# Expert tiles of two independent 128-row parts, with changed gates and a changed start of the last stage

### Which function is being tuned?

```python
xf = moe_in.reshape(N, D)                       # N = 4096, D = 256
probs = softmax(xf @ w_gate)
top_w, top_i = top_k(probs, 2)
top_w = top_w / top_w.sum(-1)
for e in range(8):
    gate_e = sum(where(top_i == e, top_w, 0))
    he = gelu(xf @ w1[e] + b1[e])               # 1024 hidden
    out = out + gate_e[:, None] * (he @ w2[e] + b2[e])
x = x_resid + out
...
x = x + cross_attention(layernorm(x), ctx)
x = x + silu_ffn(x)
```

### Which lines change?

An expert tile still has 256 rows, but in two parts of 128 rows, each with its own expert, weights and biases. A region's partial part then wastes at most 128 rows, and 36 tiles (72 parts) are always enough. Hidden products, Gelus, loads of rows and of b1 are made per part, and b2 is added where the output accumulator is emptied. The gate stage loses its b2 product, the transposes of the gates and its last step; the residual addition of batches 3 to 7 moves from GpSimd to VectorE; two batches instead of one are scattered in the expert stage. In the last stage the gathers of the first batch are issued first, and its sum, norm, split and transposes go by 128-row tiles; its first round is reordered.

```diff
-TE = 256
+TE = 128
+TR = 2 * TE
...
-TILES = CHOSEN * B * S // TE + E_N - 1
+TILES = -(-(CHOSEN * B * S // TE + E_N - 1) // 2)
+PARTS = 2 * TILES
...
+LATE = 2
...
             for k in STEPS:
                 if has(k + 2):
                     inverse(k + 2)
-                if has(k - 1) and k < B:
-                    scatter(k - 1, (0, 1))
-                if has(k + 2):
+                if 0 <= k + 2 < POOL_BASES:
                     base(k + 2)
-                if has(k - 1) and k < B:
-                    scatter(k - 1, (2, 3))
+                if 0 <= k - 1 < B - LATE:
+                    scatter(k - 1)
...
-            def add_b2(n):
-
-                dve.wait_ge(base_ready, n + 1)
-                for v in range(2):
-                    dve.wait_ge(v_ps, psV_count("b", n, v))
-                    dve.tensor_tensor(xall[:, n, 2 * v:2 * v + 2, :].rearrange("p t d -> p (t d)"), psV[v][:],
...
+            def base(n):
+
+                dve.tensor_tensor(xall[:, n], xres[n % 2][:], xall[:, n], ALU.add).then_inc(base_dve, 1)
...
-            for t in range(TT):
-                scatter_rows(pool, scr["xs"], slots, B - 1, t, last_rows, xs_out[(B - 1) % 4])
+            for n in range(B - LATE, B):
+                for t in range(TT):
+                    scatter_rows(pool, scr["xs"], slots, n, t, rows[n % 4], xs_out[n % 4])
...
                 for j in range(2):
                     fc = 2 * f + j
-                    n = 0
-                    for wp, xp in PRODUCTS:
-                        for d in range(DC):
-                            at = d * FF + fc * P
-                            last = pe.matmul(psH[f][:, j, :],
-                                             ew_to[:, ds(e, 1), 0, wp, at:at + P].rearrange("p o f -> p (o f)"),
-                                             xT[q][:, xp, d, :], start=n == 0, stop=n == len(PRODUCTS) * DC - 1)
-                            n += 1
+                    for h, e in enumerate(experts):
+                        part = slice(h * TE, (h + 1) * TE)
+                        n = 0
+                        for wp, xp in PRODUCTS:
+                            for d in range(DC):
+                                at = d * FF + fc * P
+                                last = pe.matmul(psH[f][:, j, part],
+                                                 ew_to[:, ds(e, 1), 0, wp, at:at + P].rearrange("p o f -> p (o f)"),
+                                                 xT[q][:, xp, d, part], start=n == 0,
+                                                 stop=n == len(PRODUCTS) * DC - 1)
+                                n += 1
...
-                    act.activation(hf[:, f, :], psH[f // 2][:, f % 2, :], ACT.Gelu_apprx_tanh, bias=b1[q][:, f:f + 1],
-                                   scale=1.0 / (WSCALE * XSCALE)).then_inc(h_free, 1)
+                    for h in range(2):
+                        part = slice(h * TE, (h + 1) * TE)
+                        last = act.activation(hf[:, f, part], psH[f // 2][:, f % 2, part], ACT.Gelu_apprx_tanh,
+                                              bias=b1[q][:, h, f:f + 1], scale=1.0 / (WSCALE * XSCALE))
+                    last.then_inc(h_free, 1)
...
-                dve.tensor_scalar(yo[q][:, 0, :], psY[0][:, 0:D], 1.0 / WSCALE, None, ALU.mult)
-                dve.tensor_scalar(yo[q][:, 1, :], psY[1][:, 0:D], 1.0 / WSCALE, None, ALU.mult)
+                dve.wait_ge(b2_in[q], (s - q) * 16 + 32)
+                for h in range(2):
+                    dve.scalar_tensor_tensor(out=yo[q][:, h, :], in0=psY[h][:, 0:D], scalar=1.0 / WSCALE,
+                                             in1=b2[q][:, h, :],
+                                             op0=ALU.mult, op1=ALU.add)
                 dve.drain().then_inc(y_free, 1)
...
+            dve.wait_ge(x_in[0], 16)
+            for t in range(TT):
+                dve.wait_ge(yg_first[t], 16 * CHOSEN)
+                for k in range(CHOSEN):
+                    link(dve.scalar_tensor_tensor(out=xin[0][:, t, :], in0=yg[0][:, t, k, :],
+                                                  scalar=gsel[:, k, t:t + 1], in1=xin[0][:, t, :], op0=ALU.mult,
+                                                  op1=ALU.add))
+                link(dve.bn_stats(stats[:, t, :], xin[0][:, t, :]))
```

More of the change, by code:

```diff
@@ L1247, in has, with psV_count @@
         return 0 <= n < B
[L1249 to L1257, removed]
+    STEPS = range(-3, B)
+    POOL_BASES = 3
+    def psV_count(n, v):
+        return 2 * n + v + 1
     with nc.Block(no_gpsimd_drain=True) as block:
@@ L1301, in base, with scatter @@
                 pool.wait_ge(y1_ready, n + 1)
[L1302 to L1309, removed]
+                pool.wait_ge(v_free, psV_count(n, 1))
+                pool.tensor_tensor(xall[:, n], xres[n % 2][:], xall[:, n], ALU.add).then_inc(base_pool, 1)
+            def scatter(n):
+                pool.wait_ge(z_ready, n + 1)
+                pool.wait_ge(slot_ready, n + 1)
+                for t in range(TT):
                     scatter_rows(pool, scr["xs"], slots, n, t, y[n % 4], xs_out[n % 4])
@@ L1384, in weights @@
                 link(dve.reciprocal(tot[:], tot[:]))
[L1385 to L1388, removed]
+                link(dve.tensor_tensor(gate[n % 2][:, :, 0, :], ex[:],
+                                       tot[:, :].unsqueeze(2).to_broadcast([P, TT, E_N]), ALU.mult))
             def places(n):
@@ L1423, in _ @@
                     offset(k + 2)
-                if has(k - 1):
-                    add_b2(k - 1)
                 if has(k):
                     weights(k)
+                if POOL_BASES <= k + 2 < B:
+                    base(k + 2)
+                if has(k):
                     places(k)
@@ L1442, in first_norm @@
                 if n >= 2:
-                    act.wait_ge(base_ready, n - 1)
+                    if n - 2 < POOL_BASES:
+                        act.wait_ge(base_pool, n - 1)
+                    else:
+                        act.wait_ge(base_dve, n - 1 - POOL_BASES)
                     act.wait_ge(z_ready, n - 1)
@@ L1521, in _ @@
                         last.then_inc(v_ps, 1)
-                n = k - 1
+                n = k
                 if has(n):
-                    pe.wait_ge(gates_ready, n + 1)
-                    pe.wait_ge(slot_ready, n + 1)
+                    pe.wait_ge(yT_ready, n + 1)
+                    if n >= 1:
+                        pe.wait_ge(l_free, n)
                     for t in range(TT):
-                        last = pe.transpose(psG[0:E_N, t * P:(t + 1) * P], gate[n % 2][:, t, 0, :], ident[:])
-                    last.then_inc(gT_ps, 1)
+                        for d in range(DC):
+                            last = pe.matmul(psL[:, t * E_N:(t + 1) * E_N], yT[:, d, t * P:(t + 1) * P], wg[:, d, :],
+                                             start=d == 0, stop=d == DC - 1)
+                    last.then_inc(l_ps, 1)
                 n = k + 3
@@ L1539, in _, with phase_experts @@
                     transposes(pe, psT, y[n % 4], ident[:]).then_inc(tr_ps, 1)
[L1540 to L1553, removed]
-                    for t in range(TT):
-                        for d in range(DC):
-                            last = pe.matmul(psL[:, t * E_N:(t + 1) * E_N], yT[:, d, t * P:(t + 1) * P], wg[:, d, :],
-                                             start=d == 0, stop=d == DC - 1)
-                    last.then_inc(l_ps, 1)
                 if has(k):
                     positions(k)
-def phase_experts(nc, c, scr, ew_to, ew_in, slots, hist, ones, xs_out, ys_tile, last_rows):
+def phase_experts(nc, c, scr, ew_to, ew_in, slots, hist, ones, xs_out, ys_tile, rows):
     moving = Arena(ys_tile)
     xt = [moving.take([P, 2, D]) for p in range(2)]
[L1567 to L1570, removed]
+    xf = [moving.take([P, DC, TR]) for p in range(2)]
+    hf = moving.take([P, FC, TR])
+    hl = [c.sb(f"hl{p}", [P, 2, FC, TR], F16) for p in range(2)]
+    xT = [c.sb(f"xT{p}", [P, 2, DC, TR], F16) for p in range(2)]
     yo = [c.sb(f"yo{p}", [P, 2, D]) for p in range(2)]
-    b1 = [c.sb(f"b1_{p}", [P, FC]) for p in range(2)]
+    b2 = [c.sb(f"b2_{p}", [P, 2, D]) for p in range(2)]
+    b1 = [c.sb(f"b1_{p}", [P, 2, FC]) for p in range(2)]
     NM = B * S // TE
-    grid_i, grid = c.sb("grid_i", [P, NM], I32), c.sb("grid", [P, NM])
-    tile_i, tile_f = c.sb("tile_i", [P, TILES], I32), c.sb("tile_f", [P, TILES])
+    grid, tile_f = c.sb("grid", [P, NM]), c.sb("tile_f", [P, PARTS])
     regions = c.sb("regions", [P, E_N])
@@ L1600, in phase_experts @@
                            "y_ps", "y_free"))
-    xt_in, y_out = ([c.sem(f"{n}{p}") for p in range(2)] for n in ("xt_in", "y_out"))
+    xt_in, b2_in, y_out = ([c.sem(f"{n}{p}") for p in range(2)] for n in ("xt_in", "b2_in", "y_out"))
     N_SET = 8
@@ L1607, in tiles @@
             body(s, s)
-        with eng.Fori(1, TILES // 2) as i:
+        with eng.Fori(1, (TILES - 1) // 2) as i:
```

(131 more changed lines are left out.)

130 lines of the change are left out of this document (57 added, 73 removed).

### What did one profiled run look like?

One profiled execution on the slowest core, in us unless ns is written; L12 is line 12 of the kernel. 1 busy time (PEld: TensorE's weight loads), 2 busy tenths in 40 slices (PEclk: granted clock), 3 DMA queues, 4 the chain that ended last, 5 costly groups with the idle time before them and its releaser, 6 DMA issues. The chain is left out here.

```text
span 1967.8 us, 40145 instructions
## 1 busy us (share of the span) xinstructions
PE 1731.6 (88%) x13889; PEld 1066.1 (54%) x13890; DVE 1277.2 (65%) x2266; ACT 1084.0 (55%) x2089; POOL 588.5 (30%) x492
## 2 busy tenths in 40 slices
PE   7979888899799799999698499999999648999997
PEld 4632222222376444444476388888888525655655
DVE  6768877899366677876477355455555346666763
ACT  5528777888554377777442144444444235556552
POOL 5534788850241133333257300000000132322000
PEclk9989989999999799999776599999999879999999
DMA  7732666530134122110613311111111232222000
GB/s 227 238 134 89 205 195 207 187 108 17 57 109 129 49 64 77 49 50 11 258 56 121 107 48 45 48 48 45 47 48 48 96 123 77 79 82 75 32 12 22
DMA packets 105411, 182.98 MB, mean 93 GB/s; under 512 B 16424, under 2 KB 78016, under 8 KB 101440
## 3 DMA queue, kind: packets, MB, share of 16 engines
q1 hardware_dynamic: 98560, 163.41, 25.4%
q0 software_dynamic: 6144, 16.79, 2.6%
q10 hardware_dynamic: 576, 1.05, 0.1%
HBM read 107.01 MB, written 69.74 MB: 90 GB/s over the span
## 5 line engine op out<-in xcount | busy, mean ns | idle before, releaser
L1173 DVE TENSOR_REDUCE a_nm<-a_psS 128x2 f32<-128x1024 f32 (+1 forms) x384 | 434.5, 1175 | 59.7 <-PE a_psS L1023 48.1
L1153 ACT ACTIVATE a_prob<-a_psE 128x512 f32<-128x512 f32 (+2 forms) x660 | 336.8, 562 | 105.9 <-PE a_psE L1045 102.6
L1045 PE MATMUL a_psE<-wall 50*128 50x512 f16 (+3 forms) x1024 | 284.6, 352 | 30.5 <-DMA wall<-a_nrow 18.4
L1023 PE MATMUL a_psS<-wall 49*128 49x512 f16 (+4 forms) x1024 | 269.2, 364 | 30.1 <-DVE a_nm L1173 13.2
L1785 ACT ACTIVATE rows<-ex_psH,ex_b 128x256 f32<-128x256 f32 x312 | 130.7, 470 | 216.4 <-PE ex_psH L1816 216.4
L1816 PE MATMUL ex_psH<-ex_xT,wall 128*128 128x256 f16 x1872 | 232.6, 275 | 7.0 <-issue 3.6
L1830 PE MATMUL ex_psY<-wall,ex_hl 128*128 x1872 | 229.8, 273 | 1.4 <-DVEq L1732 0.4
L1045 PEld LDWEIGHTS a_psE<-wall 50*128 50x128 f16 x1024 | 75.1, 95 | 268.2 <-ACT a_prob L1153 111.6
L1816 PEld LDWEIGHTS ex_psH<-ex_xT,wall 128*128 x1872 | 182.8, 98 | 34.0 <-issue 12.2
L1830 PEld LDWEIGHTS ex_psY<-wall,ex_hl 128*128 128x128 f16 x1872 | 179.3, 98 | 32.0 <-issue 10.9
L1743 DVE CAST ex_hl<-rows 128x512 f16<-128x512 f32 x156 | 66.7, 427 | 182.1 <-ACT rows L1785 180.3
(11 more groups left out here) (278 smaller groups left out, 3061.2 us busy)
## 6 DMA issues: line engine op xcount, KB each, us to landing
s_qk<-wall SPq DMA_DIRECT2D x32, 512.0 KB, 3.2
wall<-s_qk SPq DMA_DIRECT2D x128, 128.0 KB
xall<-in_w SPq DMA_DIRECT2D x16, 1024.0 KB, 12.2
s_ew<-xall SPq DMA_DIRECT2D x16, 1024.0 KB, 9.2
wall<-s_ew SPq DMA_DIRECT2D x14, 1024.0 KB, 10.2
rows<-s_xs SPq DMA_DIRECT2D x39, 256.0 KB, 2.6
s_ys<-ex_yo SPq DMA_DIRECT2D x39, 256.0 KB, 2.2
t_xin<-in_x SPq DMA_DIRECT2D x16, 512.0 KB, 4.1
```

What stands on the lines that cost most here:

```text
L1023: last = pe.matmul(psS[:, bank, col:col + n], Q6[s][at:at + SROWS, pr, t * P:(t + 1) * P], K6[s][at:at + SROWS, pr, 0:n], start=True, stop ...
L1045: last = pe.matmul(psE[unit % NE][:, col:col + w], K6[s][at:at + EROWS, pr, t * P:(t + 1) * P], Q6[s][at:at + EROWS, pr, S - w:S], start=T ...
L1153: act.activation(prob_of(unit)[:, 0:w], psE[unit % NE][:, 0:w], ACT.Exp, scale=ESC).then_inc(p_ready, 1)
L1173: dve.tensor_reduce(nm[G % NM_BUF][:, t, :, i], psS[:, at:at + 2, 0:n], axis=AX.X, op=ALU.max, negate=True).then_inc(s_free, 1)
```

### How long did it take before?

| what | value |
|---|---|
| median of three runs | 1971.67 us (1968.3 to 1974.73) |
| the profiled execution | 1969.85 us, span 1967.8 us |
| PE busy over the span | 1731.6 us (88%) |
| DVE, ACT, POOL busy | 1277.2, 1084.0, 588.5 us |
| stretch 1300 to 1400 us (experts) | PE busy 98.91 us, granted clock 1.00 |
| stretch 1040 to 1060 us (gates) | PE busy 17.90 us, granted clock 0.74 |
| stretch 1080 to 1120 us (gates end, experts start) | PE busy 9.03 + 4.65 us, granted clock 0.50 |
| first gate sum of the last stage to its first transposition | 1578.55 to 1589.32 us |

### What happened to the run time?

Slower: a run takes 7.0% more time than it did.

The changed kernel takes 2107.74 us (median of four runs, 2106.99 to 2111.44) against 1970.56 us before: a ratio of 1.0697 with a 95% interval of 1.0675 to 1.072. 1941 us were forecast, within 1912 to 1974 us. It became 137 us slower.

The account below looks back on a forecast made before the run. The prediction took TensorE to bound the expert stage, 39 tiles of 11.14 us. Gains of 11 us (experts), 10 us (gates) and 9 us (last stage) made 30 us less, 1941 us, 8 times in 10 between 1912 and 1974 us.

Parts of the forecast that it names:

- The half-width matmuls keep their pace: Expert stage, first product: each pair of load and 128-column matmul takes some 55 ns, half of a 256-column one's 109 ns.
- I expect only 0.1 us more per tile: Expert stage, TensorE: twice as many hidden matmuls of half the width add only 0.1 us per tile, 4 us in all.
- The strongest way to the other side: Expert stage: register-addressed weight loads not hidden behind 128 columns, 75 ns a pair, near 2005 us; slower overall 0.15.
- The wait for the output accumulator: Expert stage: TensorE waits for narrower Gelus and VectorE's emptying with bias, 0.5 us more per tile, 18 us in all.
- 11 us were forecast: Expert stage: 33 us from three fewer tiles, less 18 us of accumulator wait and 4 us for pairs, gains about 11 us.
- The gates and the experts' start: Gate stage to first tile: 20 us less, of which 10 us return through later scatters; 10 us in the sum.
- 20 us off and 10 us back: Gate stage: 20 us less through removed work and waits; 8 later scatters return 10 us ahead of the first tile.
- The last stage: Last stage: about 6 us from starting sooner and some 3 us from its first round, 9 us in the sum.
- working by tiles: Last stage: working tile by tile lets it start about 6 us sooner.
- the reordered first round: Last stage: its first round saves some 3 us.

### Why was the prediction wrong?

The main cause of the slower time is that TensorE's own instruction stream falls behind the array in every tile. Giving each half of a tile its own expert doubled the reads of the expert table into registers, each with a range check (from 2 to 4 per tile), and nearly doubled the register instructions that work out weight addresses (from 54 to 107). With expert 0's weights addressed as constants, which leaves out the choice of expert and so has none of either, the changed kernel took 1903.55 us instead of 2107.74 us, and its expert stage 411.7 us instead of 608.6 us; matmuls, loads, Gelus and waits were the same. Of the two, the addresses weigh more: with all four reads but one register for both halves (59 register instructions per tile) the stage took 490.9 us, 117.7 us less; with two reads and 104 register instructions 550.6 us, 58.0 us less. A read and its range check were not taken apart, and the two sums overlap with the falls of the clock told below.

**The half-width matmuls keep their pace: right.** The forecast read 55 ns per pair of load and matmul off some transposes. Unhindered groups of 24 take 1.34 us, 56 ns each. The Trainium skill (TensorE: Matmul & The Clock Gate, "Wait — 56ns, not 53.3ns?") gives 55 to 56 ns between back-to-back matmuls of this width, and the trace agrees; the same page's "Back-to-back issue gap" gives about 81 ns for a sustained stream of loads and matmuls, and here the trace differs, with 56 ns wherever the stream keeps up. In the kernel before, hidden matmuls cut in halves with one shared expert cost 0.3 us per tile.

**"I expect only 0.1 us more per tile": this step failed.** With the 0.5 us for the accumulator it made 11.74 us of a tile that then took 16.91 us on average. It priced the array and took for granted that instructions arrive in time. In the kernel before they did: two reads per tile left gaps of at most 0.3 us. That there was little to spare could have been tested: two idle reads more per tile, with their range checks, made its expert stage 46.5 us longer, 1.19 us per tile. In the changed kernel TensorE sits idle for 102.2 us ahead of hidden products, 2.8 us a tile on average, and hidden groups take 1.93 us at full clock; with half of the address instructions the same groups took 1.34 us. One tile of it, 16.86 us long where one with constant experts took 11.32 us, has 2.54 us of gap, 2.05 us more in the two groups that run at the lower clock behind it, and 0.59 us more in one group at full clock. The Trainium skill (Advanced Engine Details and Errata, "Sequencer Loop") says that the sequencer reads one instruction after the other, puts engine instructions into a queue and starts control instructions in its own code, while other engine instructions can still be read and queued. Here that did not keep the array supplied, as the gap at the reads and the 80 ns pairs (1.93 us by 24) show; the queue itself shows in no trace.

**The clock: not in the forecast.** Behind the gap the granted clock falls to the 1.2 GHz level, and the tile's first two groups take 4.70 us (1310.36 to 1315.06) where 2.65 us would do. This follows the gap, and only part of it is a cost of its own. In the changed kernel with two reads and 104 register instructions per tile, tiles whose clock fell were 0.5 us longer than those whose clock did not (15.48 us from 1275.26 to 1290.74, 14.98 us from 1244.88 to 1259.86, both behind a gap of 1.68 us), though their first two groups took 1.1 us longer; that fits a stream that catches up meanwhile. With four reads and 59 register instructions a tile with the fallen clock was 1.62 us longer. How much of the loss in the changed kernel it makes by itself was not separated.

**The strongest way to the other side: near the place, but another mechanism.** It named weight loads at an address from a register that are not hidden behind 128 columns, at 75 ns a pair and 2005 us. The pairs took 80 ns in some groups. But such a load by itself is hidden: with hidden matmuls cut in halves that share one register address, 24 pairs passed in 1.34 us. What slowed them is working out twice as many addresses, and it had neither the reads nor the gap, 102.2 us of idle time.

**The wait for the output accumulator: oversized.** It was to cost 0.5 us more per tile. With constant experts the group ahead of it takes 1.62 us (1307.20 to 1308.82) where 1.34 us is its pace: 0.28 us of wait, against 0.2 us before. Four narrow Gelus took 1.14 us, near the 1.24 us of the forecast, but emptying the accumulator with the bias took 0.75 us for both halves, no more than the two scalings before (0.74 us from 1302.66 us on). So the stage without reads and address instructions gains 30.9 us (442.6 to 411.7 us), where 11 us were forecast and 33 us is what three tiles of 11.14 us make.

**The gates and the experts' start: undersized.** Forecast were 10 us, measured 22.3 us (first hidden product at 1094.1 instead of 1116.4 us); only 1 us of it lies ahead of the gate stage. From that stage's first transposes to the first hidden product it took 169.9 us before and 148.6 us after; the other traces have 167.5 and 170.6 us with the old gates and 145.4 to 148.9 us with the new ones, so the gain of some 21 us is not that of one execution. Which of the forecast's terms, 20 us off and 10 us back, was too small or too large was not separated. The eight later scatters did come back ahead of the first tile: GpSimd issued sixteen one after the other, the last at 1080.55 us, and the final slots followed at 1083.08 us.

**The last stage: it gained 1.8 us instead of 9 us.** From the last store's issue to the first transposes it is 28.1 us instead of 30.3 us. In the timeline of the kernel after, VectorE has the mean and variance by 1723.9 us, but GpSimd turns to them only after the second batch's eight gathers, which now stand ahead of them:

```profile
1723.54 0.38 DVE L2167 BATCH_NORM_AGGREGATE la_mv<-la_stats 128x2 f32<-128x6 f32 x4
...
1726.57 0.95 POOL L2017 DMA_INDIRECT la_yg<-s_ys,slots  x1 [0.30 <-issue]
1727.55 0.21 POOL L2024 TENSOR_TENSOR la_var<-la_mv,la_eps 128x4 f32<-128x4 f32 x1
```

That is 3.6 us of what working by tiles had won. From the first transposes to the end it is 378.9 us instead of 378.5 us, so the reordered first round shows no gain.

### What carries over to other kernels?

When a tile's weights are picked at run time, count per tile what the engine must read into registers and how many addresses it must work out, and set that beside the array's time: a change that keeps the array's work but gives each half its own index doubles both. Halves that shared one index cost only 0.3 us per tile here. A busy engine does not show how far its instruction stream is ahead; a few idle reads added to the kernel before would have shown that little was left.

### What was not expected of the hardware?

Two reads of four bytes into registers, added with their range checks where TensorE was 99% busy, cost 1.19 us per tile. In the changed kernel with four reads but one register for both halves (an expert stage of 490.9 us), the clock behind the same gap of 1.94 to 1.96 us stayed full in seven of eleven tiles between 1200 and 1480 us and fell in four. One of these begins at 1285.77: the granted clock of the 4.63 us from there on is 0.63, against 1.00 in a tile that began at 1259.01.

```profile
1261.50:1270.00 8.50, 8.20 (x111) 7.62 (x110) 4.72 (x9) 4.63 (x15) 0.00 (x0) 1.00 0.21 44
1285.77:1290.40 4.63, 4.63 (x41) 4.11 (x42) 0.66 (x2) 1.14 (x4) 0.00 (x0) 0.63 0.09 21
```

The tile with the fallen clock took 14.71 us (1285.77 to 1300.48), the other one 13.09 us (1259.01 to 1272.10). In every run with such a gap it alternates between even and odd tiles of the loop (2.54 and 3.16 us in the changed kernel); why was not tried.
